# TensorE's order inside a tick of the second graph layer: selection-matrix work ahead of the gathered chunk's products

### Which function is being tuned?

```python
deg = jnp.maximum(segment_sum(ones, dst, 3125), 1.0); deg_isqrt = deg ** (-0.5)
h = jnp.maximum(_layernorm(x), 0.0)
x = x + layer0(h, src, dst, edge_weight, deg_isqrt[:, None], ...)   # x: 3125 x 256, 53125 edges sorted by dst
h = jnp.maximum(_layernorm(x), 0.0)
x = x + layer1(h, src, dst, edge_type_2, ...)

def layer1(feat, src, dst, rel, ...):
    S = feat[src]
    msgs = where(rel == r, edge_nn(S, W_rel[r], b_rel[r]))          # two relations, two dense steps each
    agg = segment_sum(msgs, dst)                                    # the part that the change touches
    i, f, g, o = split(agg @ W_ih.T + b_ih + b_hh, 4)
    hn = sigmoid(o) * tanh(sigmoid(i) * tanh(g))
    return relu(relu(hn @ W1.T + b1) @ W2.T + b2) @ W3.T + b3
```

### Which lines change?

In the tick loop of layer 1, TensorE issues the tick's `build` or `apply` unit before it waits for the gathered chunk of that tick and multiplies it; before, it did so behind it. Gates stay first in the tick and the three other dense steps last. The second hunk adds a wait in the branch for inputs that aren't sorted, which these inputs don't take.

```diff
@@ layer1(ordered), TensorE
                 for k in range(END):
                     if k in MLP_AT:
                         gates(MLP_AT[k], ordered)
-                    if k < TICKS and ordered:
-                        pe.wait_ge(h_1, k + 1)
-                        products(k // CH % 2, TURNS + k // CH // 2, 1, [k % CH])
                     if k in BUILD_AT:
                         build(BUILD_AT[k])
                     if k in APPLY_AT:
                         apply(APPLY_AT[k])
+                    if k < TICKS and ordered:
+                        pe.wait_ge(h_1, k + 1)
+                        products(k // CH % 2, TURNS + k // CH // 2, 1, [k % CH])
                     if k - LAYER1 in MLP_AT:
                         mlp1(MLP_AT[k - LAYER1])
@@ layer0(ordered), VectorE
                     if m == 2 * CH and not ordered:
                         dve.memset(stw[:, :, :], 0.0)
                         dve.memset(ohb[:, :, :], 0.0).then_inc(h_oh, 1)
+                        dve.wait_ge(h_oh, 1)
                     elif 2 * CH <= m < TICKS and ordered:
```

### Where does the old version spend its time?

The page is one execution under the profiler, slowest core; times in us unless marked ns, Lnnn a source line. Parts: engine busy times, 40 slices in busy tenths (PEclk is TensorE's granted clock), DMA queues, the critical chain, the costliest instruction groups (busy, mean ns, idle before and its releaser), DMA issues.

```text
span 1079.3 us, 18700 instructions
## 1 busy us (share of the span) xinstructions
PE 883.2 (82%) x6120; PEld 800.6 (74%) x6120; DVE 640.3 (59%) x2066; ACT 514.1 (48%) x1270; POOL 620.2 (57%) x632
## 2 busy tenths in 40 slices
PE   0568998998898996769996788789879997999675
PEld 0457797897797795659995588668867986788673
DVE  6468758767876853774544636375546554755231
ACT  6457756755864852526662333334325432532221
POOL 6357777777777776000022777747757674676440
PEclk9989998998998998789998998989989998999895
DMA  9223333333333338000324356526743673476230
GB/s 336 85 69 103 104 104 106 104 101 107 103 104 103 104 103 299 1 25 31 115 98 160 105 180 206 180 78 197 217 137 108 207 224 105 119 216 208 84 88 23
DMA packets 84697, 138.87 MB, mean 129 GB/s; under 512 B 12950, under 2 KB 64256, under 8 KB 84480
## 3 DMA queue, kind: packets, MB, share of 16 engines
q0 software_dynamic: 29952, 81.83, 25.2%
q1 hardware_dynamic: 54240, 55.72, 16.4%
q10 hardware_dynamic: 416, 0.17, 0.1%
HBM read 121.36 MB, written 16.31 MB: 128 GB/s over the span
## 4 chain that ended last, share of the span: by engine, by line
PE 29%; DVE 7%; DMA 6%; ACT 6%; issue 4%; DVEq 3%; POOL 2%; SPq 0%; ACTq 0%; POOLq 0%
PE ps L780 6%; DMA h0t<-message_table 5%; PE ps L716 4%; PE ps L761 4%; PE ps L693 3%; POOL msg L485 2%; PE ps L744 2%; ACT h0t L1056 2%; PE ps L556 2%; DVEq L1315 2%; PE ps L558 2%; ACT mhi L1050 2%; DVE mlo L1558 2%; PE ps L803 1%; PE ps L789 1%
## 5 line engine op out<-in xcount | busy, mean ns | idle before, releaser
L485 POOL DMA_INDIRECT msg<-message_table,st x312 | 310.7, 996 | 184.0 <-issue 139.8
L485 POOL DMA_INDIRECT msg<-ln_table,st x286 | 278.3, 973 | 110.2 <-issue 86.8
L556 PE MATMUL ps<-oh,msg 128*128 128x128 f32 x1248 | 262.7, 293 | 52.4 <-ACT msg L865 24.0
L556 PEld LDWEIGHTS ps<-oh,msg 128*128 128x128 f32 x1248 | 204.9, 198 | 66.4 <-issue 50.3
L558 PE MATMUL ps<-oh,msg 128*128 128x128 f32 x1248 | 248.6, 282 | 0.0
L558 PEld LDWEIGHTS ps<-oh,msg 128*128 128x128 f32 x1248 | 196.8, 199 | 0.0
L885 ACT ACTIVATE oh<-ohb,stw 128x128 f32<-128x128 bf16 x286 | 104.7, 389 | 51.6 <-DVE ohb L1187 51.4
L761 PE MATMUL ps<-sel_t,mhi 128*128 128x256 f32 x400 | 110.9, 309 | 16.1 <-DVE mlo L1558 16.1
L1050 ACT ACTIVATE mhi<-h0t 128x512 fp32r<-128x512 f32 x100 | 63.2, 632 | 118.1 <-PE ps L761 66.7
L1558 DVE TENSOR_TENSOR mlo<-h0t,mhi 128x512 fp32r<-128x512 f32 x100 | 69.1, 691 | 75.5 <-ACT mhi L1050 74.9
L761 PE MATMUL ps<-sel_t,mlo 128*128 128x256 f32 x400 | 101.9, 286 | 0.0
(11 more groups left out here) (162 smaller groups left out, 1771.2 us busy)
## 6 DMA issues: line engine op xcount, KB each, us to landing
h0t<-message_table SPq DMA_DIRECT2D x100, 256.0 KB, 3.7
xh<-in_x SPq DMA_DIRECT2D x10, 640.0 KB, 8.5
message_table<-h SPq DMA_DIRECT2D x8, 640.0 KB, 4.1
msg<-message_table,st POOLq DMA_INDIRECT x312, 3.0
msg<-ln_table,st POOLq DMA_INDIRECT x286, 2.8
layer_out<-xh SPq DMA_DIRECT2D x5, 640.0 KB, 5.6
h0t<-layer_out SPq DMA_DIRECT2D x15, 200.0 KB
out<-h0t SPq DMA_DIRECT2D x15, 200.0 KB
```

Source lines behind the costliest of these rows:

```text
L485: pool.indirect_dma_start(msg[:, h * CH + c, :], None, table, bass.IndirectOffsetOnAxis(ap=st[:, h, row, c:c + 1], axis=0)).then_inc(s_slo ...
L556: pe.matmul(ps[:, h, 0:P], msg[:, k, 0:P], oh[:, k, :], start=(c == 0), stop=(c == CH - 1), skip_group_check=True)
```

### How long did it take before?

| what | value |
|---|---|
| measured, median of 3 (range) | 1080.36 us (1079.31 to 1082.69) |
| profiled execution's own time | 1081.29 us |
| its span | 1079.3 us |
| TensorE matmul busy, share of the span | 883.2 us, 82% |
| VectorE, ScalarE, GpSimd busy | 640.3 us, 514.1 us, 620.2 us |
| chain that ended last: TensorE, VectorE, DMA, ScalarE | 29%, 7%, 6%, 6% |
| layer 1's tick loop in the trace | from about 600 us to 1064 us |
| TensorE busy in 650 to 700 us, 800 to 850 us, 950 to 1000 us | 42.38 us, 45.95 us, 45.51 us |
| granted TensorE clock in the same three stretches | 0.92, 0.96, 1.00 |

### What was expected?

Layer 1's tick loop was taken as bound mostly by TensorE's program order, with short waits on ScalarE and VectorE steps. Terms: 4.0 - 0.9 - 0.5 = 2.6 us slower, 1083.0 us, 8 times in 10 between 1078.5 and 1088.0.

### Did it help?

Change in run time: +0.57%.

The changed kernel takes 1087.31 us, median of 6 (1085.65 to 1088.23), against 1080.53 us for the kernel before (6 runs, 1079.31 to 1083.89). The ratio is 1.0057, with a 95% interval of 1.0039 to 1.0074: slower by 4 to 8 us. The forecast was 1083.0 us, in a range of 1078.5 to 1088.0 us.

What follows compares the result with a forecast made beforehand.

Steps and rivals of the forecast that it cites:

- The gates pay for a late addition: Gates at ticks 40, 92, 118, 248: TensorE idles about a unit's length, 3.7 us; 0.3 us more at ticks 66 and 196.
- the slack worked out at tick 40: First gates: 1.54 us from last products to gates, against about 1.5 us for the addition with hand-overs; no slack.
- The price of the addition step: VectorE's addition ahead of the gates: register load 0.87 us and addition 0.43 us, plus a hand-over at each side.
- The loop of load, copy, difference and apply keeps its pace: Layer 1's tick loop: same products between two apply units, so the loop and the gathers keep their pace, no cost.
- A unit sooner behind the gates gives 0.9 us back: Ticks 40 and 118: the apply unit ScalarE's copy awaits before evicting gates comes 0.45 us sooner, together 0.9 us gained.
- The half us for a build done during the wait for the first gather: Layer 1's start: one build done while waiting for the first gather gains 0.8 us at most, 0.5 in the sum.
- The wait only moves idle time that comes anyway, and units issued during waits for gathers save time; 1077 us: Rival: gate waits replace later ScalarE and VectorE chain idling, gather waits get used; 1077 us; faster by over 0.3%: 0.16.

### Why the prediction had the direction right and the size too small

The forecast was 2.6 us slower (1083.0 us), within a range that held the measured 1087.31 us. The measured loss is 0.57% [0.39, 0.74], about 6 us (6.8 us between the medians). So the range held the result near its upper end, and the chances favoured a change of less than 0.3% (0.45) over a slower kernel (0.39).

**The main cause.** In 13 ticks (steps of the static schedule) TensorE's unit (a `build` or an `apply`) now stands ahead of the last products of a group of 13 chunks, and this makes VectorE's addition for that group late. With the products put first again in just these ticks, the changed kernel took 1.0007 [0.9992, 1.0022] of the kernel before; with only these ticks changed, the kernel before took 1.0062 [1.0044, 1.0079]. The other 139 moved units cost less than these runs can tell: 2.4 us at most by the first interval.

**"The gates pay for a late addition": right in kind, not in size at each place.** The forecast added 3.7 us of new waiting at the gates of ticks 40, 92, 118 and 248, and 0.3 us at ticks 66 and 196, where there was none. The traces show the wait at tick 92 grow from nothing to 1.00 us and at 248 from 0.56 to 1.00 us. At 118 it was 1.02 us before and is 1.01 us after: VectorE was already late there for another reason (before the change it began the addition 1.86 us behind the end of the last products, after it 0.78 us behind), and the slack worked out at tick 40 was not that of tick 118. At tick 40 the addition was covered by a wait of 1.38 us for a gathered chunk. The price of the addition step had been taken from a register load of 0.87 us, the longest of the 48 in the trace of before; the middle one took 0.31 us, as did the one ahead of the gates of tick 40. From the start of that long load to the end of its addition 1.72 us passed (839.13 to 840.85), more than the 1.5 us that the forecast counted with both hand-overs. And the wait at tick 170 shrank from 1.20 to 0.21 us. In all the wait for the addition at the gates grew from 3.8 to 4.2 us in the changed kernel, and to 5.7 us with only the ends of even-numbered groups changed. That last kernel took 1.0043 [1.0024, 1.0061], some 4.6 us, of which the wait at the gates names 1.9 us. How the rest of it arises is open. That 4.6 us lies near the 4.0 us forecast for these places is partly luck: in the one execution of that kernel that was profiled, the loop took no longer (412.5 us from the first gather to the gates at tick 274, against 412.7 us).

**"The loop of load, copy, difference and apply keeps its pace": wrong.** This step failed, and with it a term that stood at nothing. It counted the products between two apply units, which stay the same, and left out that VectorE does the differences and the additions in one order. A late addition makes the differences behind it late. At the end of group 3 the last products ended at 667.09 us, VectorE's addition began at 668.42, the difference at 670.32, and the apply unit of tick 54 began at 671.05 us after a wait of 2.13 us, where it had waited 0.52 us. The apply units of ticks 132, 184 and 262 wait 0.95 to 0.98 us each after the change and had no wait before; part of that is won back at the unit behind (the one of tick 133 had waited 1.18 us, 0.36 us in another execution of the old order, and now doesn't). With only odd-numbered group ends changed, which lie near no gates, these four waits are there (2.15, 0.80, 0.74, 0.89 us) and the kernel took 1.0016 [0.9991, 1.0040]; with all changed but the even-numbered ends, 1.0021 [1.0001, 1.0040]. By these two medians this path is worth about 2 us; the first interval includes no loss at all, and the second goes up to 4.3 us.

**"A unit sooner behind the gates gives 0.9 us back": not found.** The unit came sooner, 3.9 us behind the start of the first gates instead of 4.5 us. But ScalarE's eviction was followed by a wait of TensorE for the difference as before (3.00 against 3.02 us), the products that used to fill in ahead of that wait now stood behind it, and the next dense step (`mlp1`) came 14.6 us behind the gates' start against 14.3 us. At tick 118 the unit came 0.5 us sooner and `mlp1` came 13.2 us behind the gates both times. The half us for a build done during the wait for the first gather wasn't found either: the last products of group 0 began 18.5 us behind the first gather, against 18.3 us. So the forecast took 1.4 us off its sum for gains that no trace shows. With them left out and the 2 us of late differences put in, its terms come to about 6 us; that is an estimate, as more than half of the gates' term wasn't seen where it was forecast.

**"The wait only moves idle time that comes anyway, and units issued during waits for gathers save time; 1077 us": not so.** The saving wasn't found. Waits for gathered chunks rose from 8.4 to 10.7 us, and with the group ends put back the other 139 moved units left the time at 1.0007 [0.9992, 1.0022], with 7.9 us of such waits. The first half of the rival is not refuted everywhere: with only even-numbered ends changed, the wait at the gates rose by 1.9 us, that for the differences fell from 16.1 to 13.1 us, and the loop took no longer in that one execution, though the kernel's median was slower.

**Lost filler.** Units that wait for an eviction soon behind gates wait 0.43 to 0.46 us longer at five places (ticks 70, 95, 148, 211 and 226), one chunk each, because a chunk no longer stands ahead of the wait. Putting the products first again in the four ticks behind every gates block removed these waits and took 1.0046 [1.0028, 1.0064]. That can't be told from the changed kernel's 1.0057. With the products first again in the last ticks of groups alone, all five waits stayed and the loss was gone (1.0007).

**The register load of the addition.** In the kernel after, the register load of the addition's address shows as a row of VectorE's sequencer (DVEq, 0.88 us at 667.12, at the end of the group of tick 51) and not of VectorE. The Trainium skill, page "Perfetto Trace Analysis", section "Sequencer Loop", says that a sequencer pushes engine instructions into a queue, where they wait, but executes control instructions itself. The trace agrees. In the kernel before, the load at the same place (0.30 us at 664.50) went on while VectorE did a difference (from 664.48 for 0.69 us), since the products had ended, and the addition at 665.31 us followed without a gap; after the change they end late, and the load is bare.

### What carries over to other kernels?

Swapping two kinds of work in one engine's order looks free when they alternate, since it only shifts a phase. Before doing it, list the few pieces of that order on which another engine waits, here the last products of a group, and keep work that nobody waits for behind them. When an engine stands in a wait, ask what else its program order holds up: here the addition was needed by the gates, but the differences that stood behind it needed nothing of it and were late all the same. And don't take the engine's wait itself for the loss: VectorE idled 10.0 us before its additions in the kernel before and 18.7 us with the group ends put back, two kernels whose times can't be told apart.

### What did the runs show of the hardware that was not expected?

The price of one hand-over depends on who comes first. At the end of the group of tick 51 in the kernel before, with the products done before VectorE arrived, the addition began with no gap (665.31 us, behind a one-hot that began at 665.09 for 0.30 us). In the changed kernel, with VectorE there first, 1.33 us passed from the end of the products (667.09) to the addition (668.42), of which 0.88 us were one wait and register step of its sequencer; at tick 90, where VectorE had been idle 1.90 us, 0.76 us passed (725.53 to 726.29), with 0.30 us for the same line. In that trace the step took 0.83 to 0.88 us at ticks 51, 129, 181 and 259, and 0.30 us at ticks 38, 90 and 194. Why was not tried.
